# A two-byte fill on GpSimd behind each unconditional gather of a graph attention and mixture-of-experts kernel

### What does this kernel compute?

```python
# graph attention: inputs = layernorm(x)
feat_all = jnp.einsum('ni,rhid->rnhd', inputs, conv_weights)
feat_src_e = feat_all[edge_type, edge_src]          # one row per edge
feat_dst_e = feat_all[edge_type, edge_dst]
el = jnp.sum(feat_src_e * attn_l[edge_type], axis=-1)
er = jnp.sum(feat_dst_e * attn_r[edge_type], axis=-1)
e = jax.nn.leaky_relu(el + er, negative_slope=0.2)
m = jax.ops.segment_max(e, edge_dst, num_segments=N_NODES)
ex = jnp.exp(e - m[edge_dst])
denom = jax.ops.segment_sum(ex, edge_dst, num_segments=N_NODES)
alpha = ex / denom[edge_dst]
h = jax.ops.segment_sum(alpha[..., None] * feat_src_e, edge_dst, num_segments=N_NODES)
x = x + h.reshape(N_NODES, 256) + h_bias
# experts: xf = layernorm(x), cw = the two largest gate probabilities, else 0
for w1, bb1, w2, bb2, we in experts:                # 8 of them, hidden width 512
    acc = acc + we[:, None] * (gelu(xf @ w1 + bb1) @ w2 + bb2)
out = x + acc
```

### What does the change do?

Behind each of the 28 unconditional row gathers of a window, and behind each of the 30 gathers of edge lists, GpSimd fills 400 two-byte numbers in each of 128 (125) partitions with zero. Nothing reads them. In phase 2 each of the 8 places of a group has its own 400 numbers, and a group's gathers start when the fills of the group before it are done (semaphore `spaced`). The conditional gathers, the scatter and the gather of node rows get no fill.

```diff
@@ phase 1 @@
+        spacer = dchunk[:].rearrange("p j e -> p (j e)")[:, 0:W * 200].bitcast(BF16).rearrange("p (w e) -> p w e", w=W)
...
                 g.indirect_dma_start(idx_all[:, w, :], None, edge_row.rearrange("(n o) -> n o", o=1),
                                      bass.IndirectOffsetOnAxis(rank_sb[:, w, 1:2].bitcast(U32), 0)
                                      ).then_inc(idx_in, 16)
+                g.memset(spacer[:, w, :], 0.0)
             pool.wait_ge(idx_in, 16 * W)
@@ phase 2 @@
+    PAUSE = 400
+    spacer = sb("spacer", [P, SLOTS, PAUSE], BF16)
...
+    spaced = sem("spaced")
...
             for n, s in enumerate((1, 3, 2, 0)):
+                after(pool, spaced, w * PAIRED + n)
                 if not isinstance(w, int) or w >= 2:
                     if s:
                         pool.wait_ge(folded, (w - 2) * 3 + (n + 1))
                     else:
                         pool.wait_ge(agg_ok, w - 1)
                     alone(pool, pool_passed)
                 lo = s * SLOTS
-                gather(rows[par], row_landed[par][s], idx_st[par], range(lo, lo + (HALF if s == 3 else SLOTS)))
+                for k in range(lo, lo + (HALF if s == 3 else SLOTS)):
+                    gather(rows[par], row_landed[par][s], idx_st[par], (k,))
+                    last = q.memset(spacer[:, k - lo, :], 0.0)
+                last.then_inc(spaced, 1)
```

### What does the profiler show before the change?

How to read it: one execution, slowest core, us unless ns; L and a number is a source line. 1 busy time by engine, 2 the same in 40 slices (tenths; PEclk the granted TensorE clock), 3 DMA queues, 4 the chain that set the end, 5 groups by cost and what they waited for, 6 DMA issues and landing times.

```text
span 2472.2 us, 26262 instructions
## 1 busy us (share of the span) xinstructions
PE 1417.6 (57%) x7197; PEld 1137.1 (46%) x7197; DVE 1187.0 (48%) x2264; ACT 655.7 (27%) x2361; POOL 1358.7 (55%) x1215
## 2 busy tenths in 40 slices
PE   6999500234725554456554445656566666565697
PEld 2444200233615544445544445555555555565585
DVE  5440123643815544355544445555555555555582
ACT  3543201112302222122222112222222223222241
POOL 0537178675866555665555666556666666666500
PEclk9999755576868777778877778878887888877898
DMA  5656473232332222322222222222222222222300
GB/s 124 183 151 180 147 236 88 75 96 64 81 93 71 62 60 73 82 77 62 60 64 66 79 75 71 64 69 72 68 73 70 71 69 71 69 71 69 72 5 3
DMA packets 85961, 206.11 MB, mean 83 GB/s; under 512 B 31329, under 2 KB 43214, under 8 KB 81784
## 3 DMA queue, kind: packets, MB, share of 16 engines
q0 software_dynamic: 57360, 152.01, 23.0%
q10 hardware_dynamic: 9452, 33.82, 4.4%
q1 hardware_dynamic: 18980, 18.80, 2.9%
HBM read 164.02 MB, written 40.46 MB: 83 GB/s over the span
## 4 chain that ended last, share of the span: by engine, by line
another core or an unknown queue 30%; issue 22%; PE 16%; DVE 10%; ACT 7%; DVEq 1%; ACTq 0%; POOL 0%; POOLq 0%
PE hid_ps L1416 9%; PE y_ps L1430 5%; ACT hT L1326 4%; ACT rows L1336 2%; DVE er_hot L980 1%; DVE xo L1179 1%; DVE score L982 1%; DVE rows L1022 1%; DVE rows L1027 1%; PE gate_ps L1408 1%; PE zt_ps L1440 1%; DVE hot L978 0%; DVE xo L1171 0%; ACT zT L1314 0%
## 5 line engine op out<-in xcount | busy, mean ns | idle before, releaser
L874 POOL DMA_INDIRECT rows<-table,idx_st x1008 | 1144.1, 1135 | 481.2 <-issue 308.4
L1430 PE MATMUL y_ps<-w,hT 128*128 128x256 f32 (+1 forms) x1920 | 509.9, 419 | 408.9 <-ACT hT L1326 253.8
L1430 PEld LDWEIGHTS y_ps<-w,hT 128*128 128x128 f32 (+1 forms) x1920 | 380.8, 206 | 499.8 <-ACT hT L1326 269.5
L1416 PE MATMUL hid_ps<-zT,w 128*128 128x128 f32 (+1 forms) x3840 | 518.1, 298 | 5.6 <-issue 5.6
L1416 PEld LDWEIGHTS hid_ps<-zT,w 128*128 128x128 f32 x3840 | 505.6, 213 | 21.9 <-ACT hT L1326 9.0
L1179 DVE SCALAR_TENSOR_TENSOR xo<-y_ps,cw,xo 128x256 f32<-128x256 f32 (+1 forms) x240 | 115.6, 482 | 708.4 <-remote 690.5
L1326 ACT ACTIVATE hT<-hid_ps,b1t 128x128 f32<-128x128 f32 (+1 forms) x960 | 270.8, 366 | 654.4 <-PE hid_ps L1416 294.5
L1027 DVE TENSOR_TENSOR rows<-rows 128x2080 f32<-128x2080 f32 x106 | 246.2, 2323 | 34.2 <-ACT rows L1336 22.4
L1022 DVE TENSOR_TENSOR rows<-rows,ex 128x2080 f32<-128x2080 f32 (+1 forms) x136 | 256.2, 1903 | 3.3 <-issue 1.2
L1408 PE MATMUL gate_ps<-gw,zT 128*128 128x8 f32 x120 | 29.4, 356 | 382.0 <-ACT zT L1314 380.3
L586 PE MATMUL feat_ps<-wc,xnT 128*125 128x512 f32 x480 | 223.9, 611 | 15.4 <-issue 13.4
(11 more groups left out here) (183 smaller groups left out, 974.0 us busy)
## 6 DMA issues: line engine op xcount, KB each, us to landing
table<-stage ACTq DMA_DIRECT2D x30, 924.0 KB
rows<-table,idx_st POOLq DMA_INDIRECT x1008
w<-in_L_ffn_W_dram SPq DMA_DIRECT2D x16, 512.0 KB
node_tab<-x_all SPq DMA_DIRECT2D x3, 1120.0 KB
table<-stage ACTq DMA_DIRECT2D x30, 107.2 KB
x_all<-in_x_dram SPq DMA_DIRECT2D x2, 1120.0 KB
wc<-_L_gnn_conv_weights_dram ACTq DMA_DIRECT2D x2, 1024.0 KB, 9.3
x_all<-in_x_dram SPq DMA_DIRECT2D x2, 560.0 KB
```

The source lines that it names most:

```text
L874: q.indirect_dma_start(buf[:, k, :], None, table, bass.IndirectOffsetOnAxis(idx[:, col + k:col + k + 1], 0)).then_inc(landed, 16)
L1416: last = t.matmul(hid_ps[e % 2][:, m * P:m * P + n], w1[:, e, k, m * P:(m + 1) * P], zT[:, k, 0:n], start=(k == 0), stop=(k == KD - 1))
L1430: last = t.matmul(y_ps[p % 2][0:n, (e % 2) * D:(e % 2 + 1) * D], hT[e % 2][:, k, 0:n], w2[:, e, k, :], start=(k == 0), stop=(k == KH - 1))
```

### How long did it take before?

| what | value |
|---|---|
| time, median of 3 runs | 2464.85 us (2462.07 to 2466.56) |
| the profiled execution's own time | 2473.88 us |
| its span | 2472.2 us |
| busy: PE, DVE, POOL, ACT | 1417.6, 1187.0, 1358.7, 655.7 us |
| granted TensorE clock, mean | 0.787 |
| software DMA queue (GpSimd's gathers and scatters) | 152.01 MB in 57,360 packets, 23.0% of 16 engines |
| chain that ended last: another core or an unknown queue | 30% |
| chain: issue, PE, DVE, ACT | 22%, 16%, 10%, 7% |

### Did it help?

Run time went down by 3.9%.

| what | before | after |
|---|---|---|
| time, median of 4 runs each | 2463.46 us | 2369.18 us (2366.85 to 2369.52) |
| ratio | | 0.9614, 95% interval 0.9597 to 0.9631 |
| span of the profiled execution | 2472.2 us | 2367.7 us |
| POOL busy | 1358.7 us | 1807.2 us |
| VectorE's wait ahead of its mixes, ended by "remote" | 690.5 us | 51.0 us |

The account below looks back on a forecast made before the run. A cycle through GpSimd bounds the kernel, 70.6 us a window; without holds 47.6 + 12.3 + about 4 gives 64, saving 6.6 x 30 = 200 us (2,270). Two thirds taken: 2,330 us, range 2,190 to 2,740.

Parts of the forecast that it names:

- a cycle through GpSimd: Loop over windows of 128 nodes: gathers, then held ScalarE and VectorE, then the next stream; 70.6 us a window.
- the density of the gathers: Loop: something about the dense stream of gathers, 1.24 us apart, holds ScalarE and VectorE, and not their data.
- TensorE had long ended the work that both waited for: Loop window: TensorE's work was done long before ScalarE and VectorE went on at 1409.2 us.
- the window that the prediction read: Loop window whose gathers run from 1356.63 to 1404.2 us, with ScalarE and VectorE going on at 1409.2 us.
- a wider gap lets the others through: Between gathers in the loop: a gap of 0.74 instead of 0.30 us should let the other engines through earlier.
- The price of a fill: GpSimd, behind each gather: a fill of 400 estimated at 0.44 us, from 0.87 ns an element.
- the 12.3 us that were predicted: GpSimd's stream in the loop: growth from 28 fills in each of 30 windows, 370 us of GpSimd time.
- The saving: Loop, if all holds go: 64 us a window instead of 70.6, 6.6 x 30 = 200 us less.
- two thirds: Whole loop: the share taken of the 200 us saving, giving 2,330 us instead of 2,270.
- The fills ahead of the loop: GpSimd ahead of the loop: 30 fills that add 13 us.
- The rival: Loop: holds last until the stream ends, fills paid in full, 2,820 us; nearly as strong, slower given 0.41.

### Why was the prediction right, and where its sum was off?

The main cause of the measured gain is that the gaps behind the gathers let TensorE's signals through to ScalarE and VectorE, which had stood until the stream of gathers was over. The time that VectorE stood ahead of its mixes with no releaser in the profile fell from 690.5 to 51.0 us. Two kernels that differ only in the length of the gap show it. With fills of 8 numbers and no stops between groups the gathers stayed 1.26 us apart, this time was 563.2 us and the kernel took as long as the one before (ratio 0.999); with fills of 400 and no stops they were 1.56 us apart, it was 46.8 us and the kernel was 4.8% faster.

Why 640 us less of waiting bought only 94: the cycle of a window is now GpSimd's stream itself, 65.6 us in the window looked at, and GpSimd is on 64% of the chain that ended last. VectorE waits for the rows instead: ahead of its scores it stands 595.1 us, before 77.7.

- **What bounds the kernel.** The prediction read a cycle through GpSimd: a stream of gathers from VectorE's first fold to its last gather, a hold of 5 us more, then compute with no gathers. Right. Its remark that the density of the gathers holds the engines, and not their data, was right for the signal: with rows of 64 instead of 1,056 bytes VectorE was held 605.1 us, and marks, small copies that wait for nothing, put just ahead of the waits for TensorE ran at once, while TensorE's finished work was answered up to 29 us late.
- **That TensorE had long ended the work that both waited for.** True of ScalarE's copy of the transposes, and only in part of VectorE's mixes. In the window that the prediction read, in the timelines of ACT and PE of the kernel before:

```profile
1385.21 1.14 ACT L1326 ACTIVATE hT<-hid_ps,b1t 128x128 f32<-128x128 f32 x4 [10.53 <-remote]
...
1386.40 3.78 PE L1430 MATMUL y_ps<-w,hT 128*128 128x256 f32 x8 [9.67 <-issue]
1389.98 0.59 PE L1404 MATMUL zt_ps<-ident,z 128*128 128x128 f32 x2
```

  The products that VectorE's last mixes need ended at 1390.18 us, as ScalarE's activation ahead of them had itself been held. So of VectorE's 30.01 us, up to 1409.28, the first 11 went to work that wasn't done and 19 to the late signal; ScalarE's copy at 1409.23 was 18.7 us late, as the transposes had ended at 1390.57. Over the whole run, read in the same way, 384 of the 690.5 us passed after TensorE's products had ended. The rest is a hold of ScalarE, handed on.
- **That a wider gap lets the others through.** Right: ScalarE's copy of the transposes starts 3 to 6 us after TensorE in the windows with many gathers where it was 14 to 31 us, and close to none in most of the late ones.
- **The price of a fill.** Estimated at 0.44 us and measured at 0.449. But a gather that follows a fill starts 0.16 us after it instead of 0.30 us after a gather, so the distance grew by 0.31 us: 28 x 0.31 = 8.7 us a window, not 12.3.
- **The terms that the sum left out.** The stops between groups cost GpSimd 58.3 us (its idle time ahead of gathers that a fill ended); without them, with the same fills, the ratio was 0.9522 instead of 0.9614. And more gathers now fall together with VectorE's weighing and folding: their mean went from 1135 to 1217 ns, x 1008 = 83 us. The two come to 141 us, 4.7 us a window. With the 8.7 the stream grew by about as much as the 12.3 us that were predicted. In a window of the kind that the prediction read, with 34 gathers, it grew from 47.6 to 62.7 us; with 2.9 us for the scatter and the node gather, estimated at 4, that is the cycle of 65.6 us, where 64 were predicted.
- **The saving.** Predicted: 70.6 us fall to 64, 6.6 us in each of 30 windows, 200 us, of which two thirds (134 us) were taken. This term was too large. The cycle fell from 71.2 to 65.6 us between the 8th and the 17th of ScalarE's copies of the transposes, in windows with 32 to 36 gathers (5.6 us), and from 60.0 to 56.3 us between the 22nd and the 27th, in windows with 28 (3.7 us): 5.1 us on average over 25 windows, 127 us. The sum used one window of many gathers for all 30, and it had no term for the two ends of the loop: the last windows, whose rows had been there early, took 18 us longer, and longer streams in the first windows cost 14 us. No row stood behind the two thirds; that 2,330 us came near the 2,369 measured is in part luck.
- **The fills ahead of the loop.** Put at 13 us, a figure that the sum for 2,330 us then left out. They cost no time: the loop's first gather of node rows started at 312.67 us before and at 312.59 us after.
- **The rival**, holds that last to the end of a longer stream, 2,820 us (it counted 28 windows where the other sum counted 30): it didn't happen. Where the gap was left at 1.26 us the holds did last to the stream's end, so it was a rival in the size of the gap and not in kind.

The collision with VectorE is plain in the timelines of DVE and POOL of the changed kernel:

```profile
1352.47 4.73 DVE L1036 TENSOR_TENSOR rows<-rows 128x2080 f32<-128x2080 f32 x2
...
1353.22 0.45 POOL L911 MEMSET spacer<- 128x400 bf16 x1
1353.83 1.81 POOL L879 DMA_INDIRECT rows<-table,idx_st  x1 [0.16 <-issue]
1355.63 0.45 POOL L911 MEMSET spacer<- 128x400 bf16 x1
1356.25 1.78 POOL L879 DMA_INDIRECT rows<-table,idx_st  x1 [0.17 <-issue]
```

While VectorE adds rows, a gather takes 1.8 us instead of 0.95, and a fill its usual 0.45. The page "SBUF — State Buffer" of the Trainium skill, section "SBUF: two separate sides", says that a VectorE operation with two SBUF inputs holds the port pair that it shares with GpSimd only against GpSimd operations that read SBUF. The trace agrees as far as it goes: the gather, which reads its indices from SBUF, is stretched, and the fill, which only writes, isn't.

The 400-number fills were also not the best way to make room. One fill behind each group of gathers, with a stop of about 1.3 us four times a window, took 2263.5 us, a ratio of 0.926: the stream stays short, and VectorE's held time ahead of its mixes was 67.3 us all the same, though ScalarE was still held 333.7 us ahead of its activations (287.9 in the kernel before).

What stays open: where TensorE's signal is kept. The runs show that it is late, that this needs neither many bytes nor code that is missing ahead of the wait, and that other engines' signals aren't late in the same stream: ScalarE's reached TensorE in 0.06 us, and in the kernel before VectorE's reached ScalarE at 1371.98 us, 0.03 us after the work had ended. The end of a matmul is modelled in the profile, so a delay between TensorE's work and its signal can't be told from one on the signal's way. With short rows each gather still made its descriptors and counted up its semaphore; no run separates these two.

### What carries over to other kernels?

A long wait that the profile puts down to "remote" on a program of one core, and that ends at one moment for several engines, is worth holding against the stream of indirect DMAs on GpSimd: if it ends a few us after the last one, look at how densely they are issued. Room between the gathers can be worth more than the GpSimd time that it costs; a few stops (here four of 1.3 us in a window, 7.4% faster) did more than a short pause behind every gather (4.8%, and 3.9% with the stops added), because the stream itself is the next bound. And when a hold goes, add up what the engine that caused it will then cost over its whole cycle, in the lightest windows as well as the heaviest.

### What did the hardware show that was not expected?

- With indirect DMAs issued every 1.25 us, a signal of TensorE reached ScalarE and VectorE up to 31 us late (transposes that ended at 708.10 us, copied at 738.97, in the kernel before); in a hold of 27 us TensorE itself had gone on with its next matmuls. With 1.56 us between them, and no stops, ScalarE's copy was at most 8.2 us late.
- The lateness doesn't depend on the bytes: with 21 MB instead of 152 MB over the run VectorE was still held 605.1 us.
- A fill of 8 numbers between two gathers costs nothing: it takes 0.12 us out of a gap of 0.30 us that is there anyway, and the gathers stay 1.26 us apart.
- A gather of 128 rows takes GpSimd 0.95 us alone, and mostly 1.8 us or more while VectorE adds or weighs rows.
